# Decoder kernel: the 64-wide attentions go two heads at a time, with column-tiled value matmuls, softmax sums added on GpSimd, and the guards' rows copied by ScalarE

**Trace summary.** How to read it: one execution, slowest core, us unless ns; L and a number is a source line. 1 busy time by engine, 2 the same in 40 slices (tenths; PEclk the granted TensorE clock), 3 DMA queues, 4 the chain that set the end, 5 groups by cost and what they waited for, 6 DMA issues and landing times. The chain is left out here.

```text
span 944.5 us, 11563 instructions; the slowest of 8 cores (940.8 to 944.5 us)
## 1 busy us (share of the span) xinstructions
PE 820.7 (87%) x4038; PEld 496.2 (53%) x4038; DVE 537.5 (57%) x1194; ACT 476.8 (50%) x898; POOL 62.7 (7%) x82
## 2 busy tenths in 40 slices
PE   1999697998997888898998898977999888898988
PEld 0565333755442444445555554743555546785667
DVE  2554685566833657777744523446675556873544
ACT  1445442345476476666553264565755357762342
POOL 1220400011201000000000000000000100004000
PEclk9999888888999999999999999989999899997899
DMA  5000201020000000000001101000000300005000
GB/s 140 3 1 1 93 0 35 1 90 1 0 1 26 0 1 1 0 1 1 0 1 40 40 1 60 1 9 0 1 1 1 128 1 1 1 1 190 0 1 6
DMA packets 3489, 20.81 MB, mean 22 GB/s; under 512 B 669, under 2 KB 1258, under 8 KB 2666
## 3 DMA queue, kind: packets, MB, share of 16 engines
q1 hardware_dynamic: 3434, 20.08, 6.3%
HBM read 19.95 MB, written 0.13 MB: 21 GB/s over the span
## 5 line engine op out<-in xcount | busy, mean ns | idle before, releaser
L1473 PE MATMUL ps<-p,v 128*128 128x512 f32 (+5 forms) x432 | 177.3, 507 | 3.6 <-DVE p L1537 3.6
L1598 ACT ACTIVATE p<-ps 128x512 f32<-128x512 f32 (+3 forms) x168 | 90.4, 543 | 124.7 <-PE ps L1451 93.0
L2353 ACT ACTIVATE v<-ps 128x512 f32<-128x512 f32 (+2 forms) x137 | 87.8, 677 | 58.2 <-PE ps L2291 55.8
L561 PE MATMUL ps<-idle,identity_b 128*128 128x512 bf16 x347 | 99.5, 416 | 13.4 <-PEq L2448 5.2
L1449 PE MATMUL ps<-q_high,k_both 128*128 128x512 f32 (+4 forms) x184 | 108.0, 587 | 2.2 <-DVE q_low L1520 2.1
L1511 DVE TENSOR_REDUCE guard_wide<-ps 128x1 f32<-128x512 f32 (+1 forms) x128 | 82.3, 656 | 15.8 <-PE ps L1408 10.0
L1473 PEld LDWEIGHTS ps<-p,v 128*128 128x128 f32 (+1 forms) x432 | 76.4, 194 | 26.1 <-DVE p L1537 9.9
L1547 DVE RECIPROCAL sums<-sums 128x128 f32<-128x128 f32 x70 | 66.4, 949 | 23.0 <-ACT sums L1576 22.3
L2387 DVE TENSOR_REDUCE guard_narrow<-ps 128x2 fp32r<-128x1024 f32 (+4 forms) x68 | 63.4, 970 | 26.7 <-PE ps L2254 26.1
L2291 PE MATMUL ps<-q_units,k_pads 128*128 128x512 f32 (+4 forms) x256 | 74.0, 384 | 2.7 <-ACT v L2353 2.3
L1408 PE MATMUL ps<-k_both,q_high 128*128 128x512 f32 (+1 forms) x128 | 65.7, 517 | 8.7 <-DVE guard_wide L1511 2.9
(11 more groups left out here) (376 smaller groups left out, 1365.6 us busy)
## 6 DMA issues: line engine op xcount, KB each, us to landing
v<-in_L_ffn_gate_up SPq DMA_DIRECT2D x1, 2816.0 KB, 14.4
weights_odd<-in_L_ffn SPq DMA_DIRECT2D x1, 2135.0 KB, 9.8
weights_odd<-in_L_attn SPq DMA_DIRECT2D x1, 2113.0 KB, 8.0
weights_odd<-in_L_xattn SPq DMA_DIRECT2D x1, 2050.0 KB, 7.9
weights_odd<-in_L_ffn SPq DMA_DIRECT2D x1, 1540.0 KB, 6.6
weights_odd<-in_L_xattn SPq DMA_DIRECT2D x1, 1359.0 KB, 5.7
weights_odd<-in_L_attn_g SPq DMA_DIRECT2D x1, 912.5 KB, 4.7
weights_even<-in_L_attn_l SPq DMA_DIRECT2D x1, 896.5 KB, 4.4
```

What stands on the lines that cost most here:

```text
L561: e.matmul(self.ps[:, bank, :], self.identity_b[:, :], self.idle[:, :], start=True, stop=True, skip_group_check=True)
L1473: last = e.matmul(ps[:, VALUE_BANK + g % 2, first:first + m], co.v[0:keys, self.v_cols(pos, t)], co.p[0:keys, n % 4, place], start=opens a ...
L1598: e.activation(co.p[0:keys, n % 4, 0:m], bank, ACT.Exp, scale=self.scale).then_inc(s["probs"], 1)
L2353: e.activation(out, src, ACT.Exp, scale=self.scale).then_inc(s["probs"], 1)
```

**Old kernel.**

| what | before |
|---|---|
| time, median of 3 runs | 966.95 us (958.5 to 969.74) |
| profiled execution: span of its slowest core | 944.5 us (cores 940.8 to 944.5) |
| TensorE busy | 820.7 us (87%) |
| VectorE busy | 537.5 us (57%) |
| ScalarE busy | 476.8 us (50%) |
| GpSimd busy | 62.7 us (7%) |
| mean granted TensorE clock, slowest core | 0.951 |

**Task.**

```python
# L1_xattn: 16 heads of 64, keys = 512 rows of x and 77 of the context
q = (ln @ Wq).reshape(B, 512, 16, 64); k, v = both(ln, context)   # 589 keys
out = softmax(q k^T / 8) v                                        # 512 queries
x = x + out.reshape(B, 512, 1024) @ Wo
# L2_xattn: the same with 8 heads, and a rotation on the context's keys
# L3_attn: 16 heads of 64, causal, no context; a core computes 256 of the 512 queries
```

**Patch.** The three wide attentions are built by a new class `Couples` in place of `Attention`. Two heads are a couple. A value matmul's stationary tile is now the 64 columns of values alone, and the two heads of a couple write partitions 0 to 63 and 64 to 127 of one bank, with column tiles 0 and 64. The sums of the probabilities over key tiles are made by GpSimd additions into a tile per head, followed per couple by two column-tiled float32 matmuls with a 128 x 64 tile of ones. ScalarE copies those sums from PSUM, VectorE inverts them and multiplies by the value bank directly; the lifts of features and sums are gone. The guard's row is copied by ScalarE, and its transposes share two banks with the scores. There are 14 probability buffers in place of 4. The output projection is done per couple inside the stream, with only the last couple's left for the end. The value projections are placed among the first couple's scores. The order of the steps is planned anew. The projections of a couple's q, k and context k, with their high and low parts on ScalarE and VectorE, do the same operations as before, in a bank that the sums share.

```diff
         self.identity_b = sb("identity_b", [128, 128], BF16)
         self.idle = sb("idle", [128, BANK], BF16)
+        self.ones_wide = sb("ones_wide", [128, 64])
         self.spread_at = spreading().at
         self.spreading = sb("spreading", [128, spreading().width], F32R)
...
+class Couples:
...
+    def expo_order(self):
+        n = len(self.step_tiles)
+        order = [(0, 0)]
+        for t in range(1, n):
+            order += [(0, t), (1, t - 1)]
+        return order + [(1, n - 1)]
...
+        def put(kind, *rest):
+            n = self.count.get(kind, 0)
+            steps.append((kind,) + rest + (n,))
+            self.count[kind] = n + 1
+        def score(c, i):
...
+        while values:
+            put("v", *values.pop(0), "s")
+        self.expo_at, waiting = {}, []
+        for c in range(self.couples):
+            steady = c > 0
+            total = len(expos)
+            jobs = [(kind, c + 2) for kind in self.kinds] if steady else \
...
+                [(kind, pair) for pair in (1, 2) for kind in self.kinds]
+            jobs = [x for x in jobs if x[1] < self.couples]
+            job_at = [max(0, (2 * i + 1) * total // (2 * len(jobs))) for i in range(len(jobs))] if steady else \
+                [min(i if i < len(self.kinds) else i + 2, total - 1) for i in range(len(jobs))]
+            first = 0 if steady else min(len(self.kinds), total // 2)
+            done = 0
+            for i, (part, t) in enumerate(expos):
+                if (part, t) == (1, 0):
+                    put("guard", 2 * c + 1)
+                self.expo_at[(2 * c + part, t)] = self.count.get("expo", 0)
+                put("expo", 2 * c + part, self.step_tiles[t])
+                for (kind, pair), at in zip(jobs, job_at):
+                    if at == i:
+                        put("pair", kind, pair)
+                if c + 1 < self.couples:
+                    want = (i + 1 - first) * 2 * scores // (total - first) if i >= first else 0
+                    while done < want:
+                        score(c + 1, done)
+                        done += 1
+                        if done == scores + 1:
+                            put("guard", 2 * c + 2)
...
+                        put("value", x[1], x[2])
+                        waiting.remove(x)
+                    x[0] -= 1
+                if c:
+                    if i == total * 4 // 10:
+                        put("sum", c - 1)
+                    at = [total * a // 10 for a in (5, 6, 7, 8)][:self.tiles]
+                    for tile in [tile for tile, a in enumerate(at) if a == i]:
+                        put("recip", c - 1, tile)
+                    if i == total - 1:
+                        put("divide", c - 1)
+                if c > 1 and i == total * 3 // 10:
+                    put("out", c - 2)
+        last = self.couples - 1
+        for _, c, t in waiting:
+            put("value", c, t)
+        put("out", last - 1)
+        put("sum", last)
+        self.steps = steps
+        self.ring = [x for x in steps if x[0] in ("score", "guard")]
+        self.misc = [x for x in steps if x[0] in ("pair", "sum")]
...
+    def probs(self, n):
+        k = n % COUPLE_P
+        if k < 4:
+            return self.sub.core.p[:, k, :]
+        at = BIG_V - COUPLE_P_IN_V * BANK + (k - 4) * BANK
+        return self.sub.core.v[:, at:at + BANK]
+    def total(self, pos):
+        k = pos % 4
+        return self.sub.core.sums[:, k, :] if k < 2 else self.sub.core.o[:, (4 + k) * N:(5 + k) * N]
+    def features_out(self, c):
+        return self.sub.core.o[:, c % 2 * N:c % 2 * N + N]
+    def inverse(self, c):
+        return self.sub.core.o[:, (2 + c % 2) * N:(3 + c % 2) * N]
+    def kept_sums(self, c):
+        return self.sub.core.o[:, (4 + c % 2) * N:(5 + c % 2) * N]
+    def score_bank(self, x):
+        return self.sub.core.ps[:, self.ring.index(x) % 2, :]
...
+    def score_ring_wait(self, e, x):
+        s, at = self.sub.s, self.ring.index(x)
+        if at < 2:
+            return
+        before = self.ring[at - 2]
+        if before[0] == "score":
+            e.wait_ge(s["maximum"], before[-1] + 1)
+        else:
+            e.wait_ge(s["guarded"], before[-1] + 1)
...
+    def guard_tensor(self, e, x):
+        co, s = self.sub.core, self.sub.s
+        pos = x[1]
+        if self.ctx:
+            e.wait_ge(s["guard_ready"], pos + 1)
+        else:
+            e.wait_ge(s["maximum"], len(self.score_steps) * (pos + 1))
+        self.score_ring_wait(e, x)
+        for i in range(self.tiles):
+            last = e.transpose(self.score_bank(x)[0:65, i * 128:i * 128 + 128], self.guard(pos)[:, i, :],
+                               co.c("identity"))
+        last.then_inc(s["guard_turned"], 1)
...
+    def value_tensor(self, e, x):
+        co, s = self.sub.core, self.sub.s
+        _, c, step, n = x
+        tiles = self.step_tiles[step]
+        e.wait_ge(s["probs"], max(self.expo_at[(2 * c + part, step)] for part in range(2)) + 1)
+        if step == 0 and c >= 2:
+            e.wait_ge(s["finished"], c - 1)
+        for t, place in zip(tiles, self.places(tiles)):
+            first, m, _ = self.queries(t)
+            for part in range(2):
+                pos = 2 * c + part
+                probs = self.probs(self.expo_at[(pos, step)])
+                last = e.matmul(self.value_bank(c)[64 * part:64 * part + 64, first:first + m],
+                                co.v[0:self.keys(t), self.v_cols(pos, t)], probs[0:self.keys(t), place],
+                                start=step == 0 and t == tiles[0], stop=step == len(self.step_tiles) - 1 and t == tiles[-1],
+                                skip_group_check=True, tile_position=(0, 64 * part))
+        last.then_inc(s["valued"], 1)
+    def sum_tensor(self, e, x):
+        co, s = self.sub.core, self.sub.s
+        c = x[1]
+        e.wait_ge(s["added_p"], self.adds_total(c))
+        self.misc_wait(e, x)
+        for part in range(2):
+            last = e.matmul(co.ps[64 * part:64 * part + 64, SUM_BANK, 0:self.nq], co.ones_wide[:, :],
+                            self.total(2 * c + part)[:, 0:self.nq], start=True, stop=True, skip_group_check=True,
+                            tile_position=(0, 64 * part))
+        last.then_inc(s["sum_made"], 1)
+    def out_tile(self, e, c, i):
+        co, w = self.sub.core, self.sub.w
+        final = c == self.couples - 1
+        biased = "bo" in self.sub.at and final
+        out = co.ps[:, SCORE_BANK + i, 0:128] if final else co.ps[:, COUPLE_OUT_BANK, i * 128:i * 128 + 128]
+        last = e.matmul(out, self.features_out(c)[:, i * 128:i * 128 + 128], w("wo")[:, c * 128:c * 128 + 128],
+                        start=final or c == 0 and i == 0, stop=final and not biased, skip_group_check=True)
+        if biased:
+            last = e.matmul(out, co.c("ones")[:, 0:128], w("bo"), start=False, stop=True, skip_group_check=True)
+        return last
...
+    def scalar(self, e):
+        co, s = self.sub.core, self.sub.s
+        for x in self.steps:
+            if x[0] == "pair":
+                self.pair_scalar(e, x)
+            elif x[0] == "v" and x[3] == "s":
+                e.wait_ge(s["values_made"], x[-1] + 1)
+                out, bank = self.v_out(x)
+                e.activation(out, bank, ACT.Copy).then_inc(s["values_kept_s"], 1)
+            elif x[0] == "guard":
+                pos = x[1]
+                e.wait_ge(s["guard_turned"], pos + 1)
+                qc = self.q_col(pos)
+                e.activation(co.q_low[64:65, qc:qc + self.nq], self.score_bank(x)[64:65, 0:self.nq], ACT.Copy)\
+                    .then_inc(s["guarded"], 1)
+            elif x[0] == "sum" and x[1] < self.couples - 1:
+                c = x[1]
+                e.wait_ge(s["sum_made"], c + 1)
+                if c >= 2:
+                    e.wait_ge(s["finished"], c - 1)
+                e.activation(self.kept_sums(c)[:, 0:self.nq], co.ps[:, SUM_BANK, 0:self.nq], ACT.Copy)\
+                    .then_inc(s["sums_kept"], 1)
+            elif x[0] == "expo":
+                _, pos, tiles, n = x
+                m, keys = self.places(tiles)[-1].stop, self.keys(tiles[-1])
+                e.wait_ge(s["expo"], n + 1)
+                if n >= COUPLE_P:
+                    valued, added = self.expo_users(n - COUPLE_P)
+                    e.wait_ge(s["valued"], valued + 1)
+                    e.wait_ge(s["added_p"], added)
+                e.activation(self.probs(n)[0:keys, 0:m], co.ps[0:keys, 2 + n % 2, 0:m], ACT.Exp, scale=self.scale)\
+                    .then_inc(s["probs"], 1)
...
+    def score_vector(self, e, x):
+        co, s = self.sub.core, self.sub.s
+        _, pos, t, n = x
+        e.wait_ge(s["score"], n + 1)
+        bank, g = self.score_bank(x), self.guard(pos)
+        if t == ("ctx",):
+            out = co.max_ctx[:, pos % 2, :]
+            source = bank[:, 0:self.tiles * 80].rearrange("p (i k) -> p i k", k=80)[:, :, 0:NC]
```

(134 more changed lines are left out.)

284 lines of the change are left out of this document (added).

**After the run.** Change in run time: +4.1%.

With the change the kernel takes 1006.35 us (median of 4 runs, 1001.39 to 1031.8) against 962.73 us before (4 runs, 956.62 to 969.74): a ratio of 1.041, 95% interval 1.029 to 1.053. It is slower. The forecast was 925 us. In some executions of these kernels the cores of one half of the chip show a lower granted clock and the time is longer; medians and ranges hold such executions, the ratios leave them out. The slowest core of the profiled execution has a span of 1001.8 us against 944.5, and a mean granted clock of 0.889 against 0.951; TensorE is busy for 833.0 us (83%) against 820.7 (87%), GpSimd for 212.5 us against 62.7.

What follows compares the result with a forecast made beforehand. TensorE was taken to bound the wide attentions. Gains of 27 us (L1_xattn), 14 (L2_xattn) and 5 (L3_attn), 46 less 5 for thin margin, about 41 us, gave 925 us, range 903 to 948.

Steps and rivals of the forecast that it cites:

- Column-tiled values halve their cost: Wide attentions: two heads' float32 value matmuls share the array, so a head's five fall from 5.1 to 2.6 us.
- the term of 5 us: L3_attn: about a quarter of the value work per head, giving a gain of 5 us.
- TensorE bounds the wide attentions: In L1_xattn TensorE is busy 17.9 to 18.2 us of every 20 at full clock, more than VectorE or ScalarE.
- the saved 1.7 us a head: Wide attentions: net gain per head, 2.1 us by busy time, counted as 1.7 because pipelined neighbours hide part of each record.
- some 13 heads: L1_xattn: heads taken to run in 120 us, giving about 9 us a head, about 5 of them value matmuls.
- VectorE and ScalarE stay below TensorE: Wide attentions: with the work they lose and trade, both engines stay less busy than TensorE, by a thin margin.
- The 5 us taken off for the thin margin: Whole sum: 5 us subtracted from the 46 us gain because VectorE and ScalarE are only thinly below TensorE.
- GpSimd is fast enough, and 14 buffers let it lag: Wide attentions: four additions of 1.3 us, 5.2 us a head, stay under the expected 7.3 us a head.
- The rival that I gave: GpSimd additions over 2 us, 9 us or more a head, hold buffers and sums: 985 us; slower overall had 0.05.
- moving the output projection into the stream: Wide attentions: it only fills gaps and shortens the ends by some us.
- ScalarE's guard copy is a fair trade: Wide attentions: ScalarE trades two lifts for a guard row and half a sum copy, VectorE loses a guard copy.

Runs made afterwards that it cites:

- the kernel with all repairs: The change plus early guard rows, early q and k projections in L3_attn and later GpSimd memsets in L3_xattn: 952.34 us, ratio 0.999 to the kernel before.

**Why the prediction was wrong.**

The forecast was 925 us, with a range from 903 to 948; the kernel took 1006.35 us. Below, the wide attentions are L1_xattn, L2_xattn and L3_attn, a couple is two heads, low time is time at a TensorE clock of 1.2 GHz, and lengths of sublayers are medians over the eight cores.

**The main cause.** The change did save TensorE's work, and put waits in its place. In the new order of steps the transposes that turn a head's guard (its negated row maxima) into a row stand directly ahead of the TensorE instruction that needs the row, or take one of the two score banks just behind a projection, whose copies and low parts keep ScalarE and VectorE busy. TensorE runs in order, so it stands for 1.6 and 1.9 us in a couple of heads; it waited 24.6 us in all for the row's copy, where it had waited 2.1 us before. In the same three attentions it stood at 1.2 GHz for 118 us, against 17 us before. With the guard rows placed one or two steps earlier, and nothing else changed, the wait was 0.6 us, the low time 59 us, and the kernel took 962.13 us: a ratio of 1.017 to the kernel before, where the change had 1.041, and 38 us less over the three wide attentions and L3_xattn, out of the 52 us that these had lost. TensorE's idle time in the wide attentions had gone from 46.8 us to 84.1, and came back to 65.1 (each on its slowest core).

**Column-tiled values halve their cost: right for the long products.** A value step of two heads took 1.08 us, where that of one head had taken 1.02. In L1_xattn the value matmuls' busy time fell from 82.4 to 44.8 us and the ones matmuls added 9.2: 28.5 us less, where 27 were forecast; in L2_xattn 12.7 less, where 14 were. For L3_attn the term of 5 us was mis-sized: its value matmuls fell from 23.8 to 17.1 us and the ones matmuls added 6.4, so 0.3 us was left (3.1 us in the kernel with all repairs, at a higher clock).

**TensorE bounds the wide attentions, so the saved 1.7 us a head come off the time: wrong, and this is the step that failed.** It rested on 18 of 20 us busy. But a matmul's record holds queueing, and neighbours that wait in turn look like a full engine. Nearly 1.8 us a head of busy time did go in L1_xattn (28.5 us over 16 heads), and the time did not follow. The couple of L1_xattn took 22.3 us before (guard copies at 412.63 and 434.91 us), or 11.1 us a head and not the 9 us that I had worked out from "some 13 heads" in 120 us; 60 products at five a head are 12 heads, or 10 us. Even with the early guard rows it takes 21.3 us: 1 us a couple was gained, not 3.4. With the early guard rows the value and ones matmuls of L1_xattn are busy for 30.3 us less than before, yet all of TensorE's records together for only 15.7 us less (191.3 to 175.6), as the other matmuls' records grew, and its idle time went from 21.6 to 26.0 us. I read this as time that the round trips between TensorE, ScalarE and VectorE had covered; the rows show the sums, and not what each round trip holds. Against 27 us less forecast for L1_xattn the change gave 3.3 us more, and with the early rows 11.2 us less than before; L2_xattn gave 10.1 more against 14 less, L3_attn 28.5 more against 5 less.

**The clock was left out.** I had taken full clock as given from rows at full clock. L3_attn went from a granted clock of 0.96 to 0.78. In the Trainium skill the page "TensorE: Matmul & The Clock Gate", Part 1, says that "the default state is throttled, and activity releases the throttle"; the trace agrees, since early guard rows halved the low time, from 118 to 59 us, with no matmul added. But the clock is not the whole: idle matmuls put at the waits took 34 us of low time out of L3_attn and shortened it by 7.9 us, their own time included.

**VectorE and ScalarE stay below TensorE: right by busy time, and no help.** In L1_xattn they are busy for 131 and 117 us of 216, yet TensorE stood for single results of theirs. The 5 us taken off for the thin margin did not cover this.

**GpSimd is fast enough, and 14 buffers let it lag: right.** Its additions took 1.27 us, where 1.3 were forecast, and TensorE's matmuls waited 1.2 us for them in the whole kernel; ScalarE did not wait for them. The rival that I gave, additions of over 2 us, did not come. What moving the output projection into the stream gave was not measured by itself.

**ScalarE's guard copy is a fair trade: right by itself, but the wrong question.** With the copy back on VectorE, at the same places, the kernel took 1006.19 us and TensorE waited 24.4 us for it. What mattered was its place.

**Not foreseen at all:** an untouched sublayer, L3_xattn, became 10.4 us longer, as VectorE's first operations there waited for GpSimd's memsets. With the memsets held back until VectorE had normalized it took 42.2 us, 1 us less than before the change. With this, the early guard rows and earlier projections together the kernel took 952.34 us, a ratio of 0.999 (0.994 to 1.003): the loss is undone in the sum, with L1_xattn 11.2 us shorter than before and L3_attn 14.4 us longer, and nothing is gained.

**Open.** L3_attn stays 14 us longer than before, with 20 us more of low time, and its cause is not shown. Projections one step earlier took 9.1 us of waiting for k away from the next score, and gave 7.6 us of waiting for maxima and 3.0 us of waiting for k elsewhere. A plan in which all of them stand further ahead was not tried. Of the 59 us of low time that stay with the early rows it is not shown how much comes from the waits that are left and how much from the lesser work. Why VectorE's operation came in after one memset before the change and after three with it, when the memsets began the same 0.49 us ahead of it, was not settled either.

**What to carry to other kernels.**

Before counting saved TensorE time, measure the period of one loop of the work (a head, a couple) and compare it with the sum of the products' own times; what lies between is round trips. In this kernel 28.5 us of products saved in one sublayer took at most 11.2 us off its length; the rest went into longer records of the other matmuls and into idle time. When steps are ordered anew on in-order engines, list for each instruction the latest producer of its operands and what stands ahead of that producer in its own engine's queue. Compare the lengths of the untouched sublayers too.

**What the runs showed of the hardware.**

VectorE's operations with a scalar operand, from SBUF to SBUF, waited for GpSimd's memsets: 0.17 us alone for 128x2, 0.48 us with the wait before the change, and 4.09 us with it, to the end of the third memset in a row (910.83 and 910.81); with the memsets held back it took 0.17 us again. A reciprocal between them took its 0.17 us. The Trainium skill, "SBUF — State Buffer", section "Who interferes with whom", says of VectorE's two-port modes and GpSimd that whoever issues first gets the shared ports for the whole instruction and the other fully blocks. The trace agrees on the blocking; it lasted here past the end of the memset that had been first.

Two 64-column float32 products with different moving operands ran side by side in nearly the time of one: 1.08 us for four records against 1.02 us for two, and 44.8 us for the 160 value records of L1_xattn against 82.4 us for as many before.

Placing the guard's transposes one or two steps earlier, with no work added or taken away, moved TensorE's time at 1.2 GHz in the three wide attentions from 118 to 59 us.
